# Mixture-of-experts outputs: one adding indirect DMA per slot tile in place of a slot array and gathers

**Profiler page.** The page is one execution under the profiler, slowest core; times in us unless marked ns, Lnnn a source line. Parts: engine busy times, 40 slices in busy tenths (PEclk is TensorE's granted clock), DMA queues, the critical chain, the costliest instruction groups (busy, mean ns, idle before and its releaser), DMA issues.

```text
span 319.4 us, 6355 instructions
## 1 busy us (share of the span) xinstructions
PE 243.3 (76%) x2241; PEld 210.2 (66%) x2241; DVE 213.5 (67%) x438; ACT 135.7 (42%) x276; POOL 99.9 (31%) x81
## 2 busy tenths in 40 slices
PE   0267999899879999999995702999999999991000
PEld 0166899798769998999884701777777777760000
DVE  1698899999999999999626784433434333430934
ACT  1407856755548667675324300444343443430000
POOL 3055605325323235332000014322322232037780
PEclk9997999979979999999998555699999999998555
DMA  7930001332320412431000402344445444329687
GB/s 251 301 115 1 3 2 68 114 85 68 101 88 14 130 66 79 161 127 36 2 33 33 166 0 72 105 155 133 154 148 161 134 134 166 101 101 267 195 266 272
DMA packets 21127, 36.79 MB, mean 115 GB/s; under 512 B 2669, under 2 KB 8755, under 8 KB 21095
## 3 DMA queue, kind: packets, MB, share of 16 engines
q1 hardware_dynamic: 15958, 22.68, 20.9%
q0 software_dynamic: 3520, 11.41, 12.9%
q10 hardware_dynamic: 1616, 2.26, 2.2%
HBM read 24.08 MB, written 12.26 MB: 114 GB/s over the span
## 4 chain that ended last, share of the span: by engine, by line
PE 48%; DVE 30%; issue 6%; POOL 6%; DMA 5%; ACT 2%; SPq 1%; POOLq 1%; DVEq 0%
PE bank L1201 12%; PE bank L1214 10%; DVE key_w L823 8%; PE bank L1112 7%; PE bank L1098 6%; DVE one_src L819 4%; DVE one_key L817 4%; PE bank L1188 3%; PE bank L1033 3%; POOL xn L491 3%; PE bank L1146 2%; DVE stats L683 2%; DMA w_row<-in_edge_weight 2%; DMA xt_in<-y_slots,slot_i 1%; DVE xs L852 1%
## 5 line engine op out<-in xcount | busy, mean ns | idle before, releaser
L465 POOL TENSOR_TENSOR w_h<-stage,w_h 128x1024 f16<-128x1024 f32 x16 | 37.4, 2338 | 71.0 <-ACT w_h L538 71.0
L1098 PE MATMUL bank<-key_w,one_src 128*128 128x80 f16 x656 | 54.9, 253 | 5.8 <-DVE key_w L823 5.0
L1098 PEld LDWEIGHTS bank<-key_w,one_src 128*128 128x128 f16 x656 | 49.6, 114 | 9.4 <-DVE key_w L823 8.1
L1112 PE MATMUL bank<-xg,adj 128*128 128x128 f32 (+1 forms) x420 | 54.5, 288 | 0.0
L1112 PEld LDWEIGHTS bank<-xg,adj 128*128 128x128 f32 (+1 forms) x420 | 51.9, 201 | 0.2 <-issue 0.2
L823 DVE TENSOR_TENSOR key_w<-one_key,edge_w 128x1280 f16<-128x1280 f16 x41 | 47.0, 1147 | 0.0
L1201 PE MATMUL bank<-xT_h,w_h 128*128 128x128 f16 x576 | 45.9, 225 | 0.4 <-DVE xT_h L958 0.3
L1201 PEld LDWEIGHTS bank<-xT_h,w_h 128*128 x576 | 40.2, 99 | 5.8 <-issue 1.4
L479 POOL DMA_INDIRECT xt_in<-x_rows,node_i x24 | 22.9, 954 | 55.6 <-PE bank L1188 52.4
L577 ACT ACTIVATE adj<-bank 128x320 f32<-128x320 f32 x82 | 33.5, 439 | 14.5 <-PE bank L1098 14.2
L958 DVE TENSOR_TENSOR xT_h<-bank,xT_h 128x512 f16<-128x512 f32 x24 | 16.6, 691 | 34.1 <-ACT xT_h L636 34.1
(11 more groups left out here) (150 smaller groups left out, 328.7 us busy)
## 6 DMA issues: line engine op xcount, KB each, us to landing
stage<-in_L_ffn_W SPq DMA_DIRECT2D x16, 512.0 KB, 3.8
y_slots<-stage SPq DMA_DIRECT2D x24, 256.0 KB, 2.0
x_rows<-xn SPq DMA_DIRECT2D x10, 256.0 KB, 2.4
out<-xs SPq DMA_DIRECT2D x9, 256.0 KB
xs<-in_x ACTq DMA_DIRECT2D x2, 768.0 KB, 6.9
xs<-in_x SPq DMA_DIRECT2D x1, 768.0 KB
y_slots<-cst SPq DMA_DIRECT2D x3, 256.0 KB, 3.0
cst<-in_constants ACTq DMA_DIRECT2D x1, 411.5 KB, 3.4
```

The costliest lines, as they stand in the source:

```text
L465: pool.tensor_tensor(dest[:, 1, :], stage[:, n % 2, :], dest[:, 0, :], ALU.subtract).then_inc(s_split, 1)
L1098: ins = pe.matmul(o, one_src[:, r, q, :, u], key_w[:, r, q, :, k, u], start=(k == 0), stop=(k == 1))
L1112: ins = pe.matmul(AGG[0:m, 0:HID], adj[:, g % 2, b, 0:m], xg[:, b, :], start=(b == 0), stop=(b == TILES - 1))
```

**Starting point.**

| what | value |
|---|---|
| measured time, median of 3 runs | 321.07 us (320.48 to 322.43) |
| profiled execution, span of the core | 319.4 us, mean granted TensorE clock 0.895 |
| PE busy | 243.3 us (76%) |
| DVE busy | 213.5 us (67%) |
| ACT busy | 135.7 us (42%) |
| POOL (GpSimd) busy | 99.9 us (31%) |
| DMA moved | 36.79 MB, mean 115 GB/s |

**Task.**

```python
def reference(x, src, dst, edge_weight, W_gcn, b_gcn, W_fc, b_fc, Wr, W1, W2):
    xw = layernorm(x) @ W_gcn                                  # 1250 x 512 @ 512 x 128
    h = segment_sum(xw[src] * edge_weight[:, None], dst, 1250) + b_gcn   # 41250 edges
    x = x + h @ W_fc.T + b_fc
    xf = layernorm(x)
    probs = softmax(xf @ Wr)                                   # 8 experts
    w, idx = top_k(probs, 2)
    gates = zeros((1250, 8)).at[arange(1250)[:, None], idx].add(w)
    acc = 0
    for w1, w2, g in zip(W1, W2, gates.T):                     # 512 x 256, 256 x 512
        acc = acc + g[:, None] * (gelu(xf @ w1) @ w2)
    return x + acc
```

**Patch.** The output tensor gets 128 rows more than there are nodes, which the host side leaves out. The finished residual rows `xs` are stored to `out` right after routing's rows are stored. The gates are carried into slot order by a second product of the one-hot matrices (each gate split in two f16 parts), and ScalarE applies them while it copies an expert output out of PSUM. One indirect DMA per slot tile then adds the 128 gated rows to the rows of `out` that their nodes own; unused slots go to the extra rows. Each adding DMA waits for the landing of the one before it, since one node has two slots. The slot array, its stores, the gathers from it and the final additions on VectorE go.

```diff
@@ -123,9 +123,9 @@
 MOST = 24
 assert MOST * P >= TOP * NODES
-
-
-EARLY = 21
+OUT_ROWS = NODES + P
+LAG = 5
+G_SCALE = 4096.0
 BIG = float(1 << 20)
...
@@ -158,7 +159,8 @@
     c[:, C_TRI:C_TRI + P] = p[:, None] < p[None, :]
     c[:, C_VALID:C_VALID + TILES] = p[:, None] + P * np.arange(TILES)[None, :] < NODES
     node = p[:, None] + P * np.arange(TILES)[None, :]
-    c[:, C_TOKEN:] = (node + 1) * (node < NODES)
+    c[:, C_TOKEN:C_PAD] = (node + 1) * (node < NODES)
+    c[:, C_PAD] = NODES + 1 + p
     c[:, C_M:C_TOKEN] = np.repeat(np.arange(SLOT_TILES), EXPERTS)[None, :]
     return c
@@ -270,15 +272,14 @@
         lo_i, hi_i = edge_scratch(0, I32), edge_scratch(1, I32)
         dl, rel, clip, ok_span, ok_win = (edge_scratch(i) for i in range(2, 7))
-        y_first = xn
-
-        y_second = [hT[:, 0:DIM], hT[:, DIM:2 * DIM], wfcT[:, :], bfc[:, :], wg[:, :, :].rearrange("p k h -> p (k h)"),
-                    wfc[:, :, :].rearrange("p k h -> p (k h)")]
-        y_second += [xT[:, i, :, :].rearrange("p k n -> p (k n)") for i in range(2)]
-        y_second += [xt_in[:, i, :] for i in range(2)]
-        assert len(y_second) == TILES
         y_sb = stage[:, :, :].rearrange("p b (a d) -> p (b a) d", d=DIM)
+        wg_flat = wg[:, :, :].rearrange("p k h -> p (k h)")
+        pad_f, row_f, gate_f, slot_gate = (wg_flat[:, i * 32:i * 32 + SLOT_TILES] for i in range(4))
+        row_i = wg_flat[:, 4 * 32:4 * 32 + SLOT_TILES].bitcast(I32)
+        gate_h = wg_flat[:, 5 * 32:5 * 32 + TOP * TILES].bitcast(F16).rearrange("p (k a t) -> p k a t", k=2, a=TOP)
+        gate_at = cmp_gt[:, :, :, :].rearrange("p t i j -> p (t i j)")[:, 0:TOP * TILES * SLOT_TILES].bitcast(F16)\
+            .rearrange("p (a t k m) -> p a t k m", a=TOP, t=TILES, k=2)
         ident = cst[:, C_ID:C_ID + P]
         iota = cst[:, C_IOTA:C_IOTA + P]
...
@@ -357,10 +358,9 @@
         s_y = sem("expert_product")
         s_ysb = sem("expert_output_copied")
         s_yout = [sem(f"expert_output_stored{i}") for i in range(3)]
-        s_first = [sem("first_outputs_in0"), sem("first_outputs_in1")]
-        s_second = [sem(f"second_output_in{i}") for i in range(TILES)]
-        s_acc = sem("first_expert_added")
-        s_res = sem("result_ready")
+        s_gate_at = sem("gates_at_slot_tiles_ready")
+        s_gate_ps = sem("slot_gates_product")
+        s_gate = sem("slot_gates_ready")
         s_prep = sem("aggregate_starts_from_bias")
         s_slowT = sem("slow_transposed")
         s_slow_sc = sem("slow_scalars")
...
@@ -421,27 +419,10 @@
             for t in range(TILES):
                 sp.wait_ge(s_xn2, t + 1)
                 sp.dma_start(x_rows[t * P:(t + 1) * P, :], xn[:, t, :]).then_inc(s_rowout, 16)
-
-            def store_slots(a, b):
-                for m in range(a, b):
-                    sp.wait_ge(s_ysb, m + 1)
-                    sp.dma_start(y_slots[m * P:(m + 1) * P, :], y_sb[:, m % SB, :]).then_inc(s_yout[m % SB], 16)
-
-
-            for m in range(MOST, SLOT_TILES):
-                sp.dma_start(y_slots[m * P:(m + 1) * P, :], cst[:, 0:DIM]).then_inc(s_filler, 16)
-            store_slots(0, MOST)
-            sp.wait_ge(s_expert, 1)
-            used = sp.value_load(used_i[0:1, 0:1], min_val=0, max_val=SLOT_TILES)
-            with sp.If(used > MOST):
-                sp.wait_ge(s_filler, 16 * (SLOT_TILES - MOST))
-                store_slots(MOST, SLOT_TILES)
-            sp.end_ifs()
-            for t in range(TILES):
-                sp.wait_ge(s_res, t + 1)
                 r = P if t < TILES - 1 else LAST_ROWS
                 sp.dma_start(out[t * P:t * P + r, :], xs[0:r, t, :]).then_inc(s_out, 16)
-            sp.wait_ge(s_out, 16 * TILES)
+            sp.dma_start(out[NODES:OUT_ROWS, :], cst[:, 0:DIM]).then_inc(s_out, 16)
+            sp.wait_ge(s_out, 16 * (TILES + 1))
         @block.gpsimd
@@ -480,43 +461,33 @@
                                         in_offset=bass.IndirectOffsetOnAxis(ap=node_i[:, m:m + 1], axis=0))\
                     .then_inc(s_xin[m % SB], 16)
-            def wait_stored(n):
-                for i in range(SB):
-                    pool.wait_ge(s_yout[i], 16 * len(range(i, n, SB)))
-
-            def fetch_first(n):
-
-                for t in range(TILES):
-                    r = P if t < TILES - 1 else LAST_ROWS
-                    pool.indirect_dma_start(out=y_first[0:r, t, :], out_offset=None, in_=y_slots[0:n * P, :],
-                                            in_offset=bass.IndirectOffsetOnAxis(ap=slot_i[0:r, 0, t:t + 1], axis=0))\
-                        .then_inc(s_first[t // HALF], 16)
-
-            for m in range(MOST):
-                fill_slots(m)
-            wait_stored(EARLY)
+            def add_slots(m):
+                pool.wait_ge(s_ysb, m + 1)
+                if m:
+                    pool.wait_ge(s_yout[(m - 1) % SB], 16 * ((m - 1) // SB + 1))
+                pool.indirect_dma_start(out=out[:, :], out_offset=bass.IndirectOffsetOnAxis(ap=row_i[:, m:m + 1], axis=0),
+                                        in_=y_sb[:, m % SB, :], in_offset=None, compute_op=ALU.add)\
+                    .then_inc(s_yout[m % SB], 16)
+
+            def slot_tiles(a, b):
+                for i in range(a, b + LAG):
+                    if i < b:
+                        fill_slots(i)
+                    if i == a + LAG and a == 0:
+                        pool.wait_ge(s_out, 16 * (TILES + 1))
+                    if i >= a + LAG:
+                        add_slots(i - LAG)
+
+            slot_tiles(0, MOST)
             pool.wait_ge(s_expert, 1)
-            last_expert = pool.value_load(used_i[0:1, 1:2], min_val=0, max_val=SLOT_TILES)
-            with pool.If(last_expert <= EARLY):
-                fetch_first(EARLY)
-            pool.end_ifs()
-            wait_stored(MOST)
             used = pool.value_load(used_i[0:1, 0:1], min_val=0, max_val=SLOT_TILES)
             with pool.If(used > MOST):
-                for m in range(MOST, SLOT_TILES):
-                    fill_slots(m)
-                wait_stored(SLOT_TILES)
+                slot_tiles(MOST, SLOT_TILES)
+                for i in range(SB):
+                    pool.wait_ge(s_yout[i], 16 * len(range(i, SLOT_TILES, SB)))
             pool.end_ifs()
-            pool.wait_ge(s_filler, 16 * (SLOT_TILES - MOST))
-            last_expert = pool.value_load(used_i[0:1, 1:2], min_val=0, max_val=SLOT_TILES)
-            with pool.If(last_expert > EARLY):
-                fetch_first(SLOT_TILES)
-            pool.end_ifs()
-            for t in range(TILES):
-                r = P if t < TILES - 1 else LAST_ROWS
-                pool.indirect_dma_start(out=y_second[t][0:r, :], out_offset=None, in_=y_slots[:, :],
-                                        in_offset=bass.IndirectOffsetOnAxis(ap=slot_i[0:r, 1, t:t + 1], axis=0))\
-                    .then_inc(s_second[t], 16)
+            for i in range(SB):
+                pool.wait_ge(s_yout[i], 16 * len(range(i, MOST, SB)))
         @block.scalar
@@ -648,7 +619,10 @@
                 act.wait_ge(s_y, m + 1)
                 if m >= SB:
                     act.wait_ge(s_yout[m % SB], 16 * (m // SB))
-                act.activation(y_sb[:, m % SB, :], Y[m % 2][:, :], ACT.Copy, scale=1.0 / WS).then_inc(s_ysb, 1)
+                if m == 0:
+                    act.wait_ge(s_gate, 1)
+                act.activation(y_sb[:, m % SB, :], Y[m % 2][:, :], ACT.Copy,
+                               scale=slot_gate[:, m:m + 1]).then_inc(s_ysb, 1)
             def slot_tiles(a, b):
                 for i in range(a, b + 2):
@@ -942,7 +916,6 @@
                                    .broadcast_to([1, SLOT_TILES, EXPERTS]), ALU.is_ge))
             step(dve.tensor_reduce(expert_f[:, :], done_m[:, :, :], AX.X, ALU.add))
             dve.tensor_copy(used_i[:, 0:1], after[0:1, EXPERTS - 1:EXPERTS])
-            dve.tensor_copy(used_i[:, 1:2], first[0:1, EXPERTS - 1:EXPERTS])
             dve.tensor_scalar(expert_i[:, :], expert_f[:, :], float(EXPERTS - 1), None, ALU.min).then_inc(s_expert, 1)
             for a in range(TOP):
@@ -950,6 +923,23 @@
                                        ALU.is_equal))
                 step(dve.tensor_tensor(cand[:, a, :, :], cand[:, a, :, :], pr[:, :, :], ALU.mult))
                 step(dve.tensor_reduce(gate[:, a, :], cand[:, a, :, :], AX.X, ALU.add))
+
+            step(dve.tensor_scalar(gate_h[:, 0, :, :], gate[:, :, :], G_SCALE, None, ALU.mult))
+            step(dve.scalar_tensor_tensor(out=gate_h[:, 1, :, :], in0=gate[:, :, :], scalar=G_SCALE,
+                                          in1=gate_h[:, 0, :, :], op0=ALU.mult, op1=ALU.subtract))
+            for k in range(2):
+                for a in range(TOP):
+                    dve.tensor_tensor(gate_at[:, a, :, k, :], one_tile[:, a, :, :],
+                                      gate_h[:, k, a, :].rearrange("p (t o) -> p t o", o=1).broadcast_to(wide),
```

(42 more changed lines are left out.)

**After the run.** Change in run time: +9.8%.

The kernel after takes 352.62 us (median of 4 runs, 352.33 to 354.22), the kernel before 321.46 us in the same comparison: a ratio of 1.098, 95% interval 1.093 to 1.103. The profiled execution took 352.83 us, with a span of 351.0 us. It became slower although it moves less: 31.14 MB by DMA instead of 36.79 MB.

A forecast was written before the change was run, and what follows sets the result against it. The serial chain of 24 adding DMAs was taken to bound the kernel: 210 + 24 x 4.8 = 325 us, plus 1 us for the end and 1.7 us between span and measured median, gave 328 us, range 304 to 352.

The forecast's parts named there:

- The tail goes: After the last expert copy: the last gathers, gated additions and last store, some 28 us, disappear except for one final add.
- The chain and not TensorE sets the end: In the slot-tile stage: 24 serial adding DMAs at about 4.8 us each outlast TensorE's 3.5 us a tile.
- The start: First add of the chain: at about 210.2 us, 1.5 to 2 us behind the earlier kernel's first copy.
- The link: One step of the chain of adds: GpSimd's wake plus issue to landing of an adding DMA, about 4.8 us.
- The gap between a landing and the next issue: GpSimd's wake between two adding DMAs: about 0.25 us, read from a row gather issued after a matmul.
- The landing: Issue to landing of an adding DMA: 3.6 us as for a row gather, plus an estimated 0.5 to 1.5 us.
- The end: Close of the program after the chain of adds: 1 us.

**Why the direction was right and the size wrong.**

The kernel became slower by 31 us because the 24 adding DMAs wait for one another, and one link takes 5.70 us where TensorE needs 3.5 us for a tile. With the adds left out the kernel took 291.5 us; with the adds in two independent chains on two output tensors that were not summed, each landing as slow as ever, 302.5 us; with one chain 352.6 us, against 321.5 us before the change.

- **The tail goes.** The prediction put the work behind the last expert copy at some 28 us and took it away. Right: without any adds the kernel is 30 us faster than before.
- **The chain and not TensorE sets the end.** Right. GpSimd waited 65.5 us for landings after, and 1.0 us with two chains, where the adds were issued every 3.52 us.
- **The start.** The prediction put the first add at about 210.2 us, with 1.5 to 2 us for carrying the gates into slot order. Measured 210.65 us. The number was near, but in part by luck: the first copy out of PSUM began only 1.1 us later than before (209.11 against 208.00 us), and 0.85 us then passed between its end and the first add, a gap that the prediction took as 0.25 us.
- **The link was mis-sized: 4.8 us against 5.70 us.** This is the step that failed, and over the 23 links it is worth some 21 of the 25 us that the forecast of 328 us was short by. Two terms of it were too small. The gap between a landing and the next issue was taken as 0.25 us, from a row gather that waits for TensorE with one wait; measured 0.8 us. Here two waits stand ahead of the DMA, and the wait for the landing became an instruction of its own, after which 0.75 us pass. Exchanging the two waits brought the link to 5.18 us and the time to 340.2 us. The landing was taken as 3.6 us of a gather plus an add of 0.5 to 1.5 us, 4.55 us of the 4.8 us; measured 4.9 us. That base was the wrong one: a plain indirect write of the same rows lands in 2.8 us and the adding costs 2.1 us, more than the range given to it. That the landing was off by no more than 0.35 us is luck, as two errors partly cancelled.
- **The end was mis-sized: 1 us against 4.5 us.** GpSimd drains its queue when its program ends, here for 3.99 us. Before, its sequencer came to the end of its program at 301.1 us and the drain lay under the last gathers and stores; after, GpSimd ends last, and the drain is bare.
- **The range.** With a link of 5.70 us, the last landing of 4.7 us and that end the sum is 210.65 + 23 x 5.70 + 4.7 + 4.5 = 351 us of span; the measured 352.62 us lie just beyond the upper bound of 352 us. The dearer gap alone is worth 12 us of the miss, the landing 8 us, the end 3.5 us.

Of an accumulating DMA the Trainium skill (DMA: Bandwidth & Descriptors, Rules for kernel authors) says that it reads its destination and writes it later with nothing that holds the bytes in between, so that another write that lands in between is lost, and asks to wait for the earlier DMA's semaphore. That is why the chain can't just be dropped here, where each node has two slots; no run here shows a lost addition. The Trainium skill (DMA: Bandwidth & Descriptors, Anatomy of one DMA) fits 2.0 us plus bytes at 436 GB/s to a DMA issued from GpSimd, an estimate of 2.6 us for 256 KB: the plain indirect write agrees with its 2.8 us. The row gathers of the same size (3.4 us without the adds, 3.6 us before) and the adding write (4.9 us) took longer; for these the measured times decide.

Not tried: a chain that waits only where two slot tiles may share a node (tiles of one expert never do), two chains whose tensors are summed in the end, and adds issued so close together that their moving overlaps. What inside GpSimd takes the extra 0.5 us of the separate wait isn't shown by the runs.

**What to carry to other kernels.**

Price a chain of dependent DMAs as its number of links times gap plus issue to landing, and hold one link against the time that one step takes on the engine it is to hide behind: 5.70 against 3.5 us over 23 links is some 51 of the 61 us that the adds cost here (352.6 against 291.5 us), whatever the bytes saved. Read the gap from an instruction with the same number of waits, and let the DMA instruction itself hold the wait that ends last; here it held the one written first of the two. When the last work moves to another engine, look at what that engine does at its end.

**What the runs showed of the hardware that was not expected.**

- An adding indirect DMA of 128 rows of 2 KB lands in 4.9 us, a plain one in 2.8 us; it moves for 2.2 us in 144 packets instead of 0.75 us in 80. Adding DMAs to two tensors in turn, issued every 3.5 us, still land in 4.9 us each; their moving did not overlap, so what they do to each other when it does is not shown.
- On GpSimd an adding DMA starts 0.3 us after the landing it waits for when its own instruction holds that wait, and 0.8 us after it when the wait is a separate instruction.
- GpSimd's drain at the end of its program took 3.99 us after the last adding DMA had landed, and 3.99 us after the last plain one too; with the adds left out it took 4.09 us from 270.7 us on, under TensorE's work, and the span ended 0.5 us behind the last copy.
- TensorE's mean granted clock in the stage of the tiles was 1.00 before (230 to 255 us), the upper of its two levels (2.4 GHz), and 0.93 after (230 to 300 us), so that it stood at the lower one (1.2 GHz) for a part of the stage; there it had pauses for want of gathered rows, 16 of 70 us. With the adds in two chains TensorE was busy throughout (25.00 of 25 us, 230 to 255 us), and the clock stood at 1.00.
